# Cross-attention scores of four heads in one stretch of TensorE work, with four PSUM banks in rotation

### Which function is being tuned?

```python
def _attn(x, ctx, wq, wk, wv, wo, bo, heads):      # 20 heads of 16
    sim = einsum('bhid,bhjd->bhij', q, k) * scale   # 112 queries x 375 keys
    a = softmax(sim, axis=-1)
    return einsum('bhij,bhjd->bhid', a, v)... @ wo + bo

x = _attn(h1, h1, q1, k1, v1, o1_w, o1_b, heads) + x
x = _attn(h2, context, q2, k2, v2, o2_w, o2_b, heads) + x
ff = a * gelu(g) @ ff_w2 + ff_b2                    # a, g from h3 @ ff_w1
```

### What was edited?

The round of a set becomes one stretch: two maxima of set k+2 (r = 2, 3), the first two parts of heads 0 and 1, then heads 2 and 3 start, the other two maxima (r = 0, 1), and the rest. The turn of set k+1, which stood between the halves, follows the stretch, and work that stood between halves (`heads_turn`, `heads_return`, `norm_turn`, `context_keys`, `project_queries`, `cross_values(0)`) stands outside it. Maxima, turns, values and projections rotate through banks 4 to 7. On DVE three maxima stand ahead of the split and one behind it; the divisions, `heads_columns` and `norm_scale` move behind the maxima. On ACT both exponentials come ahead of the heads' copies.

```diff
-    ("x4r2", "b4", "x3r0"), ("s2a", "Sa", "s1a"), ("x4r3", "b5", "x3r1"), ("tm13", "b6", "pc0"),
-    ("x4r0", "b4", "x4r2"), ("s2b", "Sb", "s1b"), ("x4r1", "b5", "x4r3"), ("pc1", "b7", "q1"), ("x5r2", "b4", "x4r0"),
...
+    ("s2b", "Sb", "s1b"), ("x4r0", "b4", "pc0"), ("x4r1", "b5", "q1"), ("tm13", "b6", "x4r2"), ("pc1", "b7", "x4r3"),
+    ("x5r2", "b4", "x4r0"), ("x5r3", "b5", "x4r1"), ("s3a", "Sa", "s2a"), ("s3b", "Sb", "s2b"), ("x5r0", "b6", "tm13"),
+    ("x5r1", "b7", "pc1"), ("tm14", "b4", "x5r2"), ("pc2", "b5", "x5r3"), ("x6r2", "b6", "x5r0"), ("x6r3", "b7", "x5r1"),
...
+                def cross_scores(k):
+
+                    ahead = k + 2 < len(CROSS)
+                    if ahead:
+                        cross_max(k + 2, 2)
+                        cross_max(k + 2, 3)
+                    score_shift(k, 0)
+                    score_part(k, 0, 0)
+                    score_part(k, 0, 1)
+                    score_shift(k, 1)
+                    score_part(k, 0, 2)
+                    if ahead:
+                        cross_max(k + 2, 0)
+                        cross_max(k + 2, 1)
                     for jt in range(JT):
...
+                        score_part(k, 1, jt)
...
-                def open_cycle(k):
-                    cross_scores(k, 0)
+                def cross_round(k):
+                    cross_scores(k)
                     if k + 1 < len(CROSS):
                         cross_turn(k + 1)
 
-                def close_cycle(k):
-                    cross_scores(k, 1)
...
-                open_cycle(2)
-                close_cycle(2)
+                cross_round(2)
                 cross_values(1)
...
-                open_cycle(7)
+                cross_round(7)
                 heads_return(1, 0)
-                close_cycle(7)
                 cross_values(6)
                 project_out(1, 0)
-                open_cycle(8)
-                close_cycle(8)
+                cross_round(8)
                 cross_values(7)
                 norm_turn(2, 0)
-                open_cycle(9)
-                close_cycle(9)
+                cross_round(9)
...
                     if k + 2 < len(CROSS):
                         take_cross_maxima(k + 2, 2)
                         take_cross_maxima(k + 2, 3)
+                        take_cross_maxima(k + 2, 0)
                     if k + 1 < len(CROSS):
                         split_negmax(f"tm1{k + 1}")
-                    if k == 6:
-                        divide_heads(1, 0, 0)
-                    if k == 7:
-                        heads_columns(1, 0)
                     if k + 2 < len(CROSS):
-                        take_cross_maxima(k + 2, 0)
                         take_cross_maxima(k + 2, 1)
                         double_cross_maxima(k + 2)
                     if k == 6:
+                        divide_heads(1, 0, 0)
                         divide_heads(1, 0, 1)
                     if k == 7:
+                        heads_columns(1, 0)
                         add_residual(1, 0)
                         norm_stats(2, 0)
+                    if k == 8:
                         norm_scale(2, 0)
```

More of the change, by code:

```diff
@@ L365, in cross_max, with score_shift @@
                     psum.fill(mm, use)
[L367 to L373, removed]
+                def score_shift(k, half):
+                    psum.claim(pe, f"s{k}{'ab'[half]}")
                     psum.wait_emptied(pe, f"tm1{k}")
@@ L378, in cross_scores, with score_part @@
                                   start=True, stop=False)
-                    for jt in range(JT):
[L380 to L385, removed]
+                def score_part(k, half, jt):
+                    use, (b, g) = f"s{k}{'ab'[half]}", CROSS[k]
+                    for r in (2 * half, 2 * half + 1):
+                        mm = pe.matmul(ps[0:JW, r, jt * N:jt * N + N], k2T[rows_of(r), b, g // 2, jt * JW:jt * JW + JW],
+                                       q2T[rows_of(r), b, g], start=False, stop=jt == JT - 1)
+                    if jt == JT - 1:
+                        psum.fill(mm, use)
+                def cross_scores(k):
[11 more added lines that the diff above has]
+                        cross_max(k + 2, 1)
+                    for jt in range(JT):
+                        score_part(k, 1, jt)
                 def self_values(name, b, groups):
@@ L566, in _ @@
                     psum.wait_emptied(pe, f"w0{jt}")
-                def open_cycle(k):
-                    cross_scores(k, 0)
+                def cross_round(k):
+                    cross_scores(k)
                     if k + 1 < len(CROSS):
                         cross_turn(k + 1)
-                def close_cycle(k):
-                    cross_scores(k, 1)
-                open_cycle(0)
+                cross_round(0)
                 context_keys(1, 2)
-                close_cycle(0)
                 norm_turn(1, 1)
-                open_cycle(1)
+                cross_round(1)
                 cross_values(0)
-                close_cycle(1)
                 project_queries(1)
-                open_cycle(2)
-                close_cycle(2)
+                cross_round(2)
                 cross_values(1)
@@ L589, in _ @@
                     psum.wait_emptied(pe, f"c1{m}")
-                open_cycle(3)
-                close_cycle(3)
+                cross_round(3)
                 cross_values(2)
-                open_cycle(4)
-                close_cycle(4)
+                cross_round(4)
                 cross_values(3)
-                open_cycle(5)
-                close_cycle(5)
+                cross_round(5)
                 cross_values(4)
@@ L600, in _ @@
                     psum.wait_emptied(pe, f"w1{jt}")
-                open_cycle(6)
+                cross_round(6)
                 psum.wait_emptied(pe, "pc4")
                 heads_turn(1, 0, 0)
-                close_cycle(6)
                 heads_turn(1, 0, 1)
                 cross_values(5)
-                open_cycle(7)
+                cross_round(7)
                 heads_return(1, 0)
-                close_cycle(7)
                 cross_values(6)
                 project_out(1, 0)
-                open_cycle(8)
-                close_cycle(8)
+                cross_round(8)
                 cross_values(7)
                 norm_turn(2, 0)
-                open_cycle(9)
-                close_cycle(9)
+                cross_round(9)
                 pe.wait_ge(w1_loaded, 48)
@@ L747, in _ @@
                         round_negmax(f"tm1{k + 1}")
-                    if k == 1:
-                        take_heads("pc0", 0, [0])
+                    exps(f"s{k}", 1, JW, JT * N)
                     if k == 0:
                         take_context_keys(1, 2)
-                    exps(f"s{k}", 1, JW, JT * N)
-                    if k == 0:
                         norm_columns(1, 1)
+                    if 1 <= k < 9:
+                        take_heads(f"pc{k - 1}", CROSS[k - 1][0], [CROSS[k - 1][1]])
                     if k == 1:
                         take_cross_queries(1)
-                    if 2 <= k < 9:
-                        take_heads(f"pc{k - 1}", CROSS[k - 1][0], [CROSS[k - 1][1]])
                 take_heads("pc8", 1, [3])
```

### What did one profiled run look like?

The page is one execution under the profiler, slowest core; times in us unless marked ns, Lnnn a source line. Parts: engine busy times, 40 slices in busy tenths (PEclk is TensorE's granted clock), DMA queues, the critical chain, the costliest instruction groups (busy, mean ns, idle before and its releaser), DMA issues.

```text
span 140.2 us, 3301 instructions; the slowest of 8 cores (138.8 to 140.2 us)
## 1 busy us (share of the span) xinstructions
PE 129.8 (93%) x1406; PEld 97.5 (70%) x1406; DVE 63.4 (45%) x168; ACT 42.1 (30%) x95; POOL 11.4 (8%) x24
## 2 busy tenths in 40 slices
PE   5869979899899999899999999999999999999991
PEld 2349545575575845569777777679999866998870
DVE  5762076107615458775577778560144432111121
ACT  4022610640144041354655554253611110111110
POOL 0460000000001000100000000030021250000000
PEclk9999999999999999999999999999999999999999
DMA  4899999999200000000000000000000000000011
GB/s 106 179 261 243 269 276 387 292 173 352 66 5 0 0 0 5 0 0 7 0 5 0 0 5 0 5 0 5 0 7 0 0 0 0 0 5 0 0 38 44
DMA packets 5780, 9.58 MB, mean 68 GB/s; under 512 B 1107, under 2 KB 5125, under 8 KB 5445
## 3 DMA queue, kind: packets, MB, share of 16 engines
q1 hardware_dynamic: 5494, 9.22, 24.7%
q10 hardware_dynamic: 272, 0.15, 0.4%
HBM read 9.09 MB, written 0.29 MB: 67 GB/s over the span
## 4 chain that ended last, share of the span: by engine, by line
PE 58%; issue 25%; DVE 6%; DMA 5%; POOL 1%; SPq 1%; ACT 1%; DVEq 0%; POOLq 0%
PE ps L464 20%; PE ps L293 9%; PE ps L479 8%; DMA wkq_s<-in_wkq 5%; PE ps L285 4%; PE ps L301 4%; PE ps L450 2%; PE ps L355 2%; PE ps L364 2%; DVE mx L813 1%; PE ps L318 1%; PE ps L425 1%; POOL rstd L991 1%; PE ps L397 1%; DVE z L781 1%
## 5 line engine op out<-in xcount | busy, mean ns | idle before, releaser
L464 PEld LDWEIGHTS ps<-hT,w_s 128*128 128x128 f32 (+1 forms) x240 | 27.6, 191 | 1.3 <-DVE hT L789 0.5
L464 PE MATMUL ps<-hT,w_s 128*128 128x112 f32 (+1 forms) x240 | 28.3, 276 | 0.0
L704 ACT ACTIVATE probs<-ps 125x672 f32<-125x672 f32 (+2 forms) x28 | 19.1, 702 | 24.1 <-PE ps L383 19.0
L825 DVE TENSOR_REDUCE mx<-ps 112x1 f32<-112x375 f32 x40 | 19.9, 541 | 8.0 <-PE ps L364 7.9
L364 PE MATMUL ps<-k2T,q2T 32*112 32x375 f32 x80 | 20.1, 518 | 1.2 <-DVE mx L825 0.6
L383 PE MATMUL ps<-q2T,k2T 32*125 32x112 f32 x240 | 16.2, 268 | 0.0
L383 PEld LDWEIGHTS ps<-q2T,k2T 32*125 32x125 f32 x240 | 15.4, 183 | 0.0
L364 PEld LDWEIGHTS ps<-k2T,q2T 32*112 32x112 f32 x80 | 7.8, 169 | 5.9 <-DVE mx L825 3.1
L479 PE MATMUL ps<-w_s,uT 128*112 128x320 f32 x40 | 11.6, 432 | 0.0
L991 POOL TENSOR_TENSOR rstd<-var_eps,neghalf 112x1 f32<-112x1 f32 x6 | 3.5, 576 | 89.6 <-DVE var_eps L777 89.6
L301 PE MATMUL ps<-ctxT,wkv_s 128*128 128x375 f32 (+1 forms) x24 | 8.8, 488 | 0.0
(11 more groups left out here) (89 smaller groups left out, 156.1 us busy)
## 6 DMA issues: line engine op xcount, KB each, us to landing
w_s<-in_w SPq DMA_DIRECT2D x1, 2560.0 KB
w_s<-in_w SPq DMA_DIRECT2D x1, 1600.0 KB, 19.9
wvo_s<-in_wvo SPq DMA_DIRECT2D x1, 640.0 KB
wqo_s<-in_wqo SPq DMA_DIRECT2D x2, 320.0 KB
w_s<-in_w SPq DMA_DIRECT2D x1, 640.0 KB
wkq_s<-in_wkq SPq DMA_DIRECT2D x1, 448.0 KB, 5.1
ctxT<-in_ctx_t SPq DMA_DIRECT2D x2, 187.5 KB, 6.4
wkv_s<-in_wkv SPq DMA_DIRECT2D x1, 320.0 KB, 7.3
```

The costliest lines, as they stand in the source:

```text
L464: mm = pe.matmul(ps[:, psum.bank(use), k * N:k * N + N], w1_s[0:r, kt, w0:w0 + 128], member(b)[0:r, kt], start=kt == 0, stop=kt == KT - 1)
L704: psum.empty(act.activation(probs[0:keys, slot_of(name), 2 * half:2 * half + 2, 0:width], ps[0:keys, 2 * half:2 * half + 2, 0:width], ACT. ...
L825: psum.empty(dve.tensor_reduce(mx[:, maxima_of(f"tm1{k}"), r, 0:1], ps[0:N, psum.bank(use), 0:J], AX.X, ALU.max), use)
```

### How long did it take before?

| | |
|---|---|
| Time, median of 3 runs (lowest, highest) | 147.64 us (141.39, 150.72) |
| Time of the profiled execution | 141.96 us |
| Span of the profiled execution, slowest core | 140.2 us |
| Spans of the eight cores | 138.8 to 140.2 us |
| Busy: PE matmul, PE weight load | 129.8 us (93%), 97.5 us (70%) |
| Busy: DVE, ACT | 63.4 us (45%), 42.1 us (30%) |
| Granted TensorE clock, mean of the core | 1.000 |
| Chain that ended last | PE 58%, issue 25%, DVE 6%, DMA 5% |

### What was expected?

PE's program order was taken to bound these rounds, with the middle gain turning into a wait for DVE. Terms -0.4 - 1.2 + 1.0 gave about -0.6 us on 141.96; forecast 141.2 us, range 139.0 to 143.5.

### Faster or slower?

The edit cost 2.6% of the run time.

The changed kernel took 145.48 us, the median of four executions (144.85 to 145.75). The kernel before took 141.39, 141.59, 147.64 and 150.72 us; the two long ones belong to a slower state that an execution of any of these kernels can fall into, and the ratios given here leave such executions out. The ratio is 1.0256, 95% interval 1.0218 to 1.0294: slower by 2.6%, some 3.6 us. The profiled execution took 145.43 us, with a span of 143.6 us.

What follows compares the result with a forecast made beforehand.

Steps and rivals of the forecast that it cites:

- The early rounds: Rounds 0 to 2: context keys and queries on PE cover the wait for DVE; gain some 0.4 us each, 1.2.
- the loop through VectorE: Middle rounds: turn to split's end 1.47 us, reduction 0.5, next maximum to next turn 1.4; 3.4 us against 3.48.
- The middle rounds: Four rounds: PE's gain of 0.7 us becomes a wait for DVE, leaving 0.1 a round, 0.4 in all.
- The late rounds: Rounds 6 to 8: delays from divisions, copy of the heads and scaling of the norm lose 1.0 us.
- the forecast wait for the divisions: Rounds 6 to 8: the divisions delay the bank of x9r3 by an estimated 0.4 us.
- The wait for the copy of the heads: Rounds 6 to 8: output projection waits for the copy behind the split and last maximum; 0.5 us lost.
- The late scaling of the norm: Rounds 6 to 8: scaling the norm late costs 0.1 us.
- The other side named in the prediction: DVE loop longer than 3.48 by 0.3 us over seven rounds, late rounds losing 1.5 more: 145.0 us; over 2% slower, chance 0.16.

### Why was the prediction wrong?

The kernel became slower by 2.6% (ratio 1.0256, interval 1.0218 to 1.0294), where 141.2 us and no change over 2% were forecast.

The main cause is one bank. With four banks in rotation, the turn of set 1 takes the bank of a maximum of set 2. VectorE reduces that maximum only behind the residual and the norm of the second batch row, so on every core TensorE stood idle for 1.55 us before this turn. The work from the first turn to the values of set 1, the same in both kernels, took 15.70 us before and 15.88 where the clock held; with nothing but VectorE's order in that round changed, so that this reduction comes ahead of the norm, it took 14.50, so the wait cost 1.38 us. On five of the eight cores of the profiled execution the granted clock then fell to 0.50 and stayed there for up to 6.8 us, which cost 1.0 to 2.6 us more; the metric is the slowest core, which took 18.49. With that order of VectorE the kernel took 0.998 of the time before (0.992 to 1.004): the whole loss was there.

- **The early rounds, the step that failed.** The prediction gave the first three rounds a gain of 0.4 us each, 1.2 in all, because context keys and queries would cover the loop through VectorE. It followed the banks through the middle rounds, where a round is like the next one, and in late ones, not through the first. There the norm still stands in VectorE's order, and what held TensorE up was not the loop but a reduction behind that norm. The three rounds lost 0.18 us where the clock held and 2.79 on the slowest core, instead of gaining 1.2. With the reduction ahead of the norm they did gain 1.20, but that this is the forecast number is in part luck: it holds a wait of 0.63 us for the same reduction that the kernel before already had. Of the other two rounds, the one with the query projection gained 0.35 us (4.98 to 4.63), near the forecast 0.4, and the one behind the norm's turn 0.03 (3.70 to 3.67).
- **The clock had no place in the sum.** It stood at 1.00 in these rounds before, and a wait was priced at its length alone. Filling the wait with twelve matmuls whose results nothing reads, the wait's end left where it was, brought the ratio to 1.0055 (1.0014 to 1.0096): the clock is some 2 of the 2.6%.
- **The middle rounds: the mechanism was right, the gain larger.** The prediction held that TensorE's gain of 0.7 us a round would turn into a wait for the reduction behind the split, a loop of 3.4 us against 3.48. The wait came, and the round became 3.31: the split ended 1.14 us after the turn's start (1.47 before), 0.5 went for the reduction, and 1.66 until the next turn, where 1.4 was estimated. So a round gained 0.17 us; 0.1 was forecast.
- **The late rounds: the size was near, the parts were not.** The forecast was 1.0 us lost. The work from the values of set 4 to the feed-up went from 14.87 to 16.19 us, 1.32 lost. Three waits stand in it, as TensorE's timeline of core 0 shows:

```profile
86.95 0.77 PE L425 MATMUL ps<-probs,v_s 125*17 125x112 f32 x24 [0.72 <-DVE mx L823]
...
91.78 1.87 PE L293 MATMUL ps<-wqo_s,onT 128*112 128x320 f32 x6 [0.83 <-DVE onT L855]
...
96.80 0.51 PE L272 MATMUL ps<-eye,z 112*128 112x112 f32 x3 [0.80 <-DVE z L779]
```

  The first is not the forecast wait for the divisions (0.4): the values of set 5 take the bank of the last maximum of set 8 (`("pc5", "b5", "x8r1")`), whose reduction stands behind the split. Round 6 lost 0.77 us, and the next one gained 0.27 without any idle time for the divisions. The wait for the copy of the heads came, and its round lost 0.31, where 0.5 was forecast. The late scaling of the norm, priced at 0.1, came with 0.51 lost in its round.
- **The sum without the failed step.** With the reduction ahead of the norm, the rounds took 40.65 us against 41.02 before, 0.37 less, where about 0.6 less was forecast: 1.20 gained early and 0.50 in rounds 3 to 5, 1.33 lost late. (The 0.6 taken from 141.96 us would have been 141.4, not 141.2.)
- **The other side named in the prediction** had the time, 145.0 us, but not the way. It let the VectorE loop run over 3.48 us in seven rounds; the trace has it at 3.31 in the middle.

### What carries over to other kernels?

When banks or buffers begin to rotate, read each wait of the new table where the pattern starts and ends, not only where it repeats: the reader that empties the bank stands in its engine's program order, behind whatever else that engine has to do there. An idle time of TensorE is priced with the clock behind it, on the slowest of all cores; and a wait for a bank can be taken away in the order of the engine that empties it, with the banks left as they are. When a change moves the mark by which rounds are told apart, cut both traces where the same work stands ahead of the cut: from the turn of set 7 to the feed-up the late rounds here seem to lose 0.05 us (13.24 to 13.29), and with equal work they lost 1.32.

### What did the runs show of the hardware?

In the changed kernel the clock fell after the wait, when the engine was at work again: 0.8 to 1.9 us after its end on the five cores. Core 0, where TensorE's wait had ended at 59.71 (the clock is the third number from the end):

```profile
60.00:60.25 0.25, 0.25 (x3) 0.18 (x2) 0.25 (x2) 0.06 (x1) 0.00 (x0) 1.00 0.00 0
60.25:60.50 0.25, 0.25 (x2) 0.12 (x3) 0.23 (x2) 0.25 (x2) 0.00 (x0) 0.97 0.00 0
60.50:60.75 0.25, 0.25 (x2) 0.25 (x1) 0.25 (x2) 0.25 (x1) 0.00 (x0) 0.50 0.00 0
```

With the same wait put into the old kernel the clock of core 0 fell inside it, while PE stood idle (busy 0.00) until 59.90:

```profile
58.75:59.00 0.25, 0.00 (x0) 0.00 (x0) 0.15 (x1) 0.00 (x0) 0.06 (x1) 0.98 0.00 0
59.00:59.25 0.25, 0.00 (x0) 0.00 (x0) 0.25 (x2) 0.00 (x0) 0.00 (x0) 0.50 0.00 0
```

The share of 0.50 is the lower of the engine's two levels, 1.2 GHz. The Trainium skill, page "TensorE: Matmul & The Clock Gate", section "What's actually happening", names these two states, 1.2 and 2.4 GHz; the trace agrees, with 1.00 on one side and 0.50 on the other.

The same idle time did not do the same on each core. With 1.55 us idle, five of eight cores fell and three kept 1.00, each with the same 5.85 us stretch ahead; with 2.40 us in the old kernel all eight fell; with 0.58 us, and the late rounds' 0.72 to 0.83 us, none did in those stretches. Nor is a low clock the mark of this wait alone: with the wait filled by twelve matmuls, one core stood at 0.50 from 35 to 41 us, ahead of these rounds. So the time of one core, or of one execution, can miss such a cost.
